# Products of the identity ahead of TensorE's long waits, in a four-stage hybrid block

## The edit

At named places of PE's program, n products of the 128x128 f32 identity by itself are written to a PSUM bank that nothing reads at that time. There are 157: 91 in stage 1, 26 in the slots of the first FFN stage, 13 at its end, 5 at the end of the attention and 22 in the second FFN stage. The tables in the diff give the counts of each slot. In the FFN slots the wait for the emptied turn buffer (hqT) moves ahead of the wait for the quantised rows (hq), so that the products stand between the two. No wait is dropped and no other work is changed.

```diff
--- before.py
+++ after.py
@@ -226,6 +226,12 @@
             "inv": sb("inv", [P, 2, D // FP4_BLOCK]), "magic": sb("magic", [P, 2, D]), "xq": sb("xq", [P, 2, D])}
 
 
+def keep_streaming(nc, mem, out, n):
+
+    for _ in range(n):
+        nc.tensor.matmul(out, mem["ident"][:, :], mem["ident"][:, :], start=True, stop=True)
+
+
 def in_slots(slot, first, end, unroll=2):
 
     for t in range(first, end):
@@ -240,6 +246,8 @@
     HK = -(-INNER // P)
     tail = INNER - (HK - 1) * P
     HALF = INNER // 2
+    idle_before_x = {0: 6}
+    idle_before_h = {1: 11, 2: 2, tiles - 1: 7} if attention else {1: 11, 2: 2, tiles: 3}
     x = mem["x"]
     with ExitStack() as ctx:
         done = front.done
@@ -721,12 +729,13 @@
                     project(up_ps, wuT, 1 - p, 0)
                 project_turn_rows(t, 0)
                 if there(t - 1):
+                    if t - 1 >= 1:
+                        pe.wait_ge(done["hqT"], t - 1)
+                    keep_streaming(nc, mem, hT_ps[:, 0, :], idle_before_h.get(t, 0))
                     if in_parts(t - 1):
                         pe.wait_ge(done["hq_left"], 1)
                     else:
                         pe.wait_ge(done["hq"], t)
-                    if t - 1 >= 1:
-                        pe.wait_ge(done["hqT"], t - 1)
                     for k in range(HK):
                         if in_parts(t - 1) and k == 4:
                             last.then_inc(done["h_turned_left"], 1)
@@ -735,6 +744,7 @@
                         last = nc.tensor.transpose(hT_ps[0:rows, k, :],
                                                    hq[:, 1 - p, k * P:k * P + rows], ident[:, :])
                     last.then_inc(done["h_turned"], 1)
+                keep_streaming(nc, mem, up_ps[:, 1, 0:P], idle_before_x.get(t, 0))
                 if there(t + 2):
                     pe.wait_ge(done["xq"], t + 3)
                     if t + 2 >= 1:
@@ -802,6 +812,9 @@
             enter(pe)
             in_slots(slot, front.READY - 4, last_slot)
             in_slots(tail_slot, last_slot, tail_end)
+            if proj:
+                pe.wait_ge(attention["done"]["unit_max"], 6)
+                keep_streaming(nc, mem, unit_banks[5][:, 0:P], 13)
 
 
 
@@ -822,6 +835,11 @@
 MADE = 8
 
 DEEP = 3
+
+IDLE_MATMULS = {(-1, "x"): 14, (0, "v"): 4, (0, "level 2"): 3, (0, "x"): 3, (0, "level 4"): 3,
+                (1, "level 2"): 6, (1, "level 64"): 7, (1, "level 4"): 3, (2, "level 2"): 5, (2, "level 64"): 9,
+                (CHUNKS - 2, "level 8"): 9, (CHUNKS - 1, "level 8"): 5, (CHUNKS, "output"): 5,
+                (CHUNKS + 1, "output"): 12, (CHUNKS + 1, "out"): 3}
 
 
 
@@ -1622,6 +1640,11 @@
         def _(pe):
             mm = nc.tensor.matmul
 
+            def idle(t, place):
+
+                bank = u_ps[:, 0, 0, :] if (t, place) == (2, "level 2") else bank7[:, 0:P]
+                keep_streaming(nc, mem, bank, IDLE_MATMULS.get((t, place), 0))
+
             def turn_x(j, p):
 
                 pe.wait_ge(done["xn"], j + 1)
@@ -1795,32 +1818,40 @@
                     scores(t, p, 0)
                 if last:
                     outputs(t - 2, p_last)
+                idle(t, "v")
                 if nxt:
                     project_v(t + 1, p_next)
                 if late:
                     scores(t - 1, p_late, 5)
                 for n in before:
                     turn_weights(n)
+                idle(t, "level 2")
                 if now:
                     scores(t, p, 1)
                 if there(t - 3):
                     project_output(t - 3, (t - 3) % DEEP)
                 if last and hands_on(t - 2):
                     state_sums(t - 2, p_last)
+                idle(t, "level 64")
                 if late:
                     scores(t - 1, p_late, 6)
+                idle(t, "x")
                 if there(t + 2):
                     turn_x(t + 2, (p + 2) % DEEP)
                 if nxt:
                     project_gate(t + 1, p_next)
+                idle(t, "level 4")
                 if now:
                     scores(t, p, 2)
                 if there(t + 2):
                     project_qk(t + 2, (p + 2) % DEEP)
+                idle(t, "level 8")
                 if now:
                     scores(t, p, 3)
+                idle(t, "output")
                 if last:
                     turn_output(t - 2, p_last)
+                idle(t, "out")
                 if t - 2 == tiles - 1:
                     project_output(t - 2, p_last)
                 if late and hands_on(t - 1):
@@ -2419,7 +2450,10 @@
                         scores(m + 1, hh)
                 while units:
                     next_unit()
+            pe.wait_ge(done["unit_max"], len(UNITS))
+            keep_streaming(nc, mem, MX[:, 2, 0:P], 2)
             turn_half(len(PHASES) - 1)
+            keep_streaming(nc, mem, MX[:, 2, 0:P], 3)
             turn_output(HALF_TILES)
             for c in range(HALF_TILES, TILES_B):
                 if c + 1 < TILES_B:
```

## The program it belongs to

```python
x = tokens                                   # 8 x 1024 x 256, one row of 1024 tokens per core
x = x + gated_linear_attention(layernorm(x)) # stage 1
x = x + ffn(layernorm(x))                    # stage 2
x = x + rope_causal_attention(layernorm(x))  # stage 3, 16 heads of 16
x = x + ffn(layernorm(x))                    # stage 4, same weights as stage 2

def gated_linear_attention(x):               # 2 heads of 128
    q, k, v = silu(x @ wq), sigmoid(x @ wk), x @ wv
    f = 1 - k
    theta = cumsum(sign(f - 0.5)) * PI
    qr, kr = concat(q*cos(theta), q*sin(theta)), concat(k*cos(theta), k*sin(theta))
    for t in tokens:                         # S is the state
        S = S * f[t] + outer(kr[t], v[t]);  o[t] = (qr[t] * scale) @ S
    return layernorm_w(o * sigmoid(x @ wg1 @ wg2)) @ wo

def ffn(x):                                  # 256 -> 704 -> 256
    return fp4(silu(fp4(x) @ fp4(wg).T) * (fp4(x) @ fp4(wu).T)) @ fp4(wd).T
# fp4: blocks of 16, scaled by the largest / 6 and rounded to the FP4 grid
```

## The kernel as it stood

| what | value |
|---|---|
| time before, median of 3 runs | 559.21 us |
| the profiled execution's own time | 557.33 us |
| its span, slowest core | 555.5 us |
| granted TensorE clock, mean of that core | 0.938 |
| PE, DVE, ACT, POOL busy | 85%, 75%, 46%, 47% |
| the clock's shortfall (1 less the granted clock, times the stretch), 0 to 180 us | 22.3 us |
| 180 to 320 us | 5.1 us |
| 320 to 460 us | 1.7 us |
| 460 us to the end | 5.3 us |
| PE's waits: for the normalised rows (L1633, three times, longest 7.9 us) | 12.8 us |
| PE's waits: for the quantised hidden rows (L735, seven times) | 11.7 us |
| PE's waits: for POOL's and DVE's score operands (L1674) | 14.8 us |

### One profiled run, no edit

How to read it: one execution, slowest core, us unless ns; L and a number is a source line. 1 busy time by engine, 2 the same in 40 slices (tenths; PEclk the granted TensorE clock), 3 DMA queues, 4 the chain that set the end, 5 groups by cost and what they waited for, 6 DMA issues and landing times.

```text
span 555.5 us, 8955 instructions; the slowest of 8 cores (552.8 to 555.5 us)
## 1 busy us (share of the span) xinstructions
PE 472.2 (85%) x2994; PEld 310.9 (56%) x2994; DVE 416.7 (75%) x951; ACT 256.9 (46%) x592; POOL 261.5 (47%) x397
## 2 busy tenths in 40 slices
PE   3586688887885878999899779999999987879996
PEld 3465677776774555665565545444544325556664
DVE  0888989998576689976548878996768532888964
ACT  3533557565253211223578546567577773212111
POOL 3478989999643375675844103000000120566441
PEclk9877799998697989999899989999999998989998
DMA  7920000000001100000000000000000000000000
GB/s 204 293 50 1 1 2 1 2 1 1 1 0 40 39 0 2 0 1 0 1 0 2 2 2 2 2 2 1 1 2 2 2 2 0 0 11 10 19 11 28
DMA packets 8126, 10.27 MB, mean 18 GB/s; under 512 B 969, under 2 KB 7634, under 8 KB 8018
## 3 DMA queue, kind: packets, MB, share of 16 engines
q1 hardware_dynamic: 8082, 9.71, 6.6%
HBM read 8.60 MB, written 1.05 MB: 17 GB/s over the span
## 4 chain that ended last, share of the span: by engine, by line
PE 52%; DVE 20%; POOL 15%; issue 7%; ACT 4%; DMA 0%; DVEq 0%; POOLq 0%; ACTq 0%
PE att_OT_ps L2349 6%; PE ffn_shared_ps L768 5%; PE att_ST L2332 5%; PE att_MX L1931 4%; PE ffn_up_ps L651 4%; PE ffn_gate_ps L651 3%; PE gla_z_ps L1732 3%; POOL gla_kk L1334 3%; POOL gla_ks L1335 3%; DVE att_maxes L2172 3%; POOL gla_prod L1317 2%; PE ffn_hT_ps L735 2%; POOL att_QT L1363 2%; PE gla_score_ps L1674 2%; PE ffn_gate_ps L669 2%
## 5 line engine op out<-in xcount | busy, mean ns | idle before, releaser
L2286 ACT ACTIVATE att_PT<-att_ST 128x512 f32<-128x512 f32 (+3 forms) x192 | 83.1, 495 | 32.2 <-PE att_ST L2335 23.6
L2172 DVE TENSOR_REDUCE att_maxes<-att_MX 128x1 f32<-128x512 f32 (+3 forms) x141 | 83.6, 655 | 15.7 <-PE att_MX L1934 9.6
L206 POOL TENSOR_SCALAR front_rstd<-front_mv 128x1 f32<-128x1 f32 x16 | 8.2, 511 | 142.5 <-DVE front_mv L200 142.4
L2332 PE MATMUL att_ST<-att_QT,att_KT 128*128 128x512 bf16 (+3 forms) x192 | 60.7, 328 | 2.7 <-ACT att_PT L2286 2.1
L1931 PE MATMUL att_MX<-att_KT,att_QT 128*128 128x512 bf16 (+3 forms) x176 | 54.6, 338 | 0.5 <-DVE att_maxes L2172 0.2
L768 PE MATMUL ffn_shared_ps<-wdT,ffn_hqT 128*128 128x256 f32 x192 | 51.0, 410 | 1.4 <-ACT ffn_hqT L608 0.9
L768 PEld LDWEIGHTS ffn_shared_ps<-wdT,ffn_hqT 128*128 128x128 f32 x192 | 36.1, 200 | 16.1 <-issue 7.3
L651 PE MATMUL ffn_up_ps<-wuT,ffn_xqT 128*128 128x352 f32 x128 | 44.9, 475 | 0.0
L591 ACT ACTIVATE ffn_silu<-ffn_gate_ps 128x704 f32<-128x704 f32 x16 | 12.1, 757 | 70.1 <-PE ffn_gate_ps L651 63.2
L651 PE MATMUL ffn_gate_ps<-wgT,ffn_xqT 128*128 128x352 f32 x128 | 43.4, 483 | 1.1 <-ACT ffn_xqT L614 1.1
L1674 PE MATMUL gla_score_ps<-gla_qq,gla_kk 128*128 128x64 f32 x160 | 30.0, 312 | 15.6 <-DVE gla_att L1110 7.4
(11 more groups left out here) (272 smaller groups left out, 1222.9 us busy)
## 6 DMA issues: line engine op xcount, KB each, us to landing
att_KT<-const_fills SPq DMA_DIRECT2D x1, 1024.0 KB, 11.5
att_QT<-const_fills SPq DMA_DIRECT2D x1, 1024.0 KB, 7.3
out<-x_all SPq DMA_DIRECT2D x8, 128.0 KB, 1.7
x_all<-x SPq DMA_DIRECT2D x1, 768.0 KB, 9.5
att_QT<-L_ffn_w_down SPq DMA_DIRECT2D x1, 704.0 KB, 10.3
att_QT<-L_ffn_w_gate SPq DMA_DIRECT2D x1, 640.0 KB, 6.9
att_QT<-L_ffn_w_up SPq DMA_DIRECT2D x1, 640.0 KB, 8.6
gla_mask<-const_level_masks SPq DMA_DIRECT2D x1, 448.0 KB, 9.1
```

Source lines behind the costliest of these rows:

```text
L2172: VE.tensor_reduce(unit_maxima(maxes, u), unit_part(MX[:, u % UNIT_RING, :], u), AX.X, ALU.max).then_inc(done["unit_max"], 1)
L2286: A(PT[:, m % 2, hh, cs:QHALF], ST[:, (GROUP * m + hh) % SCORE_RING, cs:QHALF], ACT.Exp, scale=SCALE_B).then_inc(done["exp"], 1)
L2332: last = mm(ST[:, n % SCORE_RING, cs:QHALF], KT[:, h, kt * P:(kt + 1) * P], QT[:, qh, h, cs:QHALF], start=True, stop=not diag)
```

## Measured

The edit saved 3.0% of the run time.

The kernel takes 541.00 us against 558.87 us before, medians of 4 runs each: a ratio of 0.9704, 95% interval 0.9686 to 0.9722, which is faster by 17.9 us. The profiled execution's slowest core spans 539.1 us.

The account below looks back on a forecast made before the run. No single engine bounds the kernel: PE holds 52% of the chain, and its clock falls to half after waits. Path gains of 21 us less about 6 taken back leave 15, so 544 us, from 537 to 554.

Parts of the forecast that it names:

- The mechanism: In PE's waits: products keep PE busy so the clock may stay up; the clock's shortfall over the span is 34 us.
- Products in a wait are free, beyond it they aren't: 157 products, about 0.25 us each, 40 us in all, ahead of PE's waits; they cost nothing where the wait is longer.
- way to a slower kernel: Waits shrink, 13 us of products fall on the path, most dips stay: about 566 us; slower by over 2%: 0.03.
- four blocks of the q and k projection in the first 73 us: Four z blocks in the first 73 us give 1.6 us each, 6.4 us.
- 4 us for 135 to 150: The stretch 135 to 150 gives 4 us of its shortfall, as DVE and POOL bind behind it.
- 3.5 for 173 to 183: The stretch from 173 to 183 us gives 3.5 us.
- the shorter dips behind it and the end: Five short stretches at about 200, 270, 325, 464 and 490 give 1 us each; the end gives 1.7.
- its 21: Gain counted on the path over all the named stretches, before anything is taken back: 21 us.
- overruns and dips that stay: Products that overrun their waits and dips that stay take back about 6 us, which leaves 15.

## Afterwards

### Why the prediction was right

The forecast was 544 us, from 537 to 554, and faster by over 2%; measured were 541.0 us, 3.2% (17.9 us) below 558.87. The mechanism was right. Four sizes in its sum were off, and that they nearly cancel is in part luck.

**The main cause: the identity products keep TensorE's clock at its upper level through the waits, and PE's own work behind the waits no longer runs at half pace.** The mean granted clock of the slowest core goes from 0.938 to 0.994. It was at two levels in the stretches read, 0.50 (1.2 GHz) and 1.00 (2.4 GHz), and before the change it fell to the lower behind PE's long waits. Sixteen records of the q and k projection that took 3.67 us at the low level take 2.03 after the change. With the products left out and the moved waits kept, the kernel took 558.72 us, and 558.41 without any of the change: the reordering gives nothing. With the same 157 products cut to 32 by 32 they fill 15 us of the waits in place of 41, the clock is 0.962 to 0.977 and the time 549.55 us: half of the gain. The Trainium skill (TensorE: Matmul & The Clock Gate, "What's actually happening") says that the array is throttled by default and that activity releases the throttle. This case's traces agree: at one place in the first stage a wait of 2.61 us was followed by a clock of 0.54 for 140 to 150 us, and with nine products in it by 1.00.

**Products in a wait are free, beyond it they aren't: right.** The forecast put a product at 0.25 us and all of them at 40 us; groups of nine to fourteen take 0.24 to 0.25 us a product, and all groups together fill 41 us of PE's time. In 11 of 26 groups no wait is left behind the products, so the change's counts are at the edge. Each product made twice brings the clock to 0.996 to 1.000 and the time to 556.35 us, where the kernel before took 558.36 in the same series, so 2.0 us of the gain are left. The forecast's way to a slower kernel was a third of the products on the path, with most dips staying: 566 us. The doubled kernel shows its first half, work pushed onto the path, without its second: almost no dips stayed, and it still ended below the kernel before.

**Where the gain arises: the stages right, three sizes wrong.** The forecast counted 6.4 us for four blocks of the q and k projection in the first 73 us, 1.6 each. The traces have the first score behind the 2.61 us wait at 135.6 us before and at 132.4 after, so this first stretch gave 3.2 us and not 6.4. Of the 3.2 us missing, 0.5 is a misreading: the fourth of these blocks took 3.12 us before and not 3.67, so it could give only 1.1. Another 0.4 is that the slowest core of the changed kernel began the projection that much later. About 1.6 is one dip that stays on six of the eight cores, behind a wait of 2.00 us at 50.3 us that has no products: cores 0 to 3, which have it in full, take 107.3 to 107.4 us from the first start of the projection's records to the last, while cores 4 and 6, which have no dip in this stage, take 105.7 and 105.8. What is left is some 0.7 us. Products that overrun can hold it, or DVE and POOL, which are busy for 9.4 to 9.9 of every 10 us from 70 to 130; no run takes that apart.

The forecast then counted 4 us for 135 to 150 and 3.5 for 173 to 183, 7.5 together. The gain from the score to the first gate product of the FFN is 6.6 us, and the dip that began at 173 ran on into these gate products: they took 4.1 us up to the first up product before and take 2.5 after, 1.6 less. That is 8.2 us. For the shorter dips behind it and the end the forecast counted 6.7 us; the traces give 5.0, once the 1.6 is booked where it belongs, and with the later stages' products alone the kernel gained 5.2.

**What is taken back: mis-sized.** The forecast took 6 us off its 21 for overruns and dips that stay. Its terms add up to 20.6 us; the traces' spans lie 16.4 apart, so 4.2 was missing there: 3.2 in the first stretch and 1.7 behind 183 us, less 0.7 that the stretch between gave more. By the medians, 17.9 us apart, 2.7 was missing. So less came off than the 6 us, for reasons that were in part others than the two named, and that is why the kernel came out 3 us faster than 544. With the first stage's products alone the kernel gained 12.5 us, with the later stages' alone 5.2, together 17.7: neither gives back what the other won.

### What to carry to other kernels

Look at the granted clock by stretches before looking at busy shares: the shortfall added up over the span was 34 us here, all but 3.4 us of it went, and the kernel gained 17.9 us, about half. A likely reason is that half-pace work costs less than its length where PE isn't what the end waits for (PE held 52% of the chain); no run tests it. Place the products ahead of waits for another engine's work, and count them so that a little wait is left behind them; no run tried fewer of the full ones, but too many were tried: doubled, they cost almost the whole gain while the clock read 1.00, so the clock alone can't tell whether the filling is right. The wait left behind each group, in brackets in the timeline, can.

### What was not expected of the hardware

The same wait makes the clock fall on one core and not on another. In the changed kernel core 0 and core 6 both wait 2.00 us at the same instruction. The timelines of core 0 and of core 6:

```profile
52.26 0.66 PE L1697 MATMUL gla_score_ps<-gla_qq,gla_kk 128*128 128x64 f32 x2 [2.00 <-DVE gla_qs L1110]
```

```profile
50.56 0.41 PE L1697 MATMUL gla_score_ps<-gla_qq,gla_kk 128*128 128x64 f32 x2 [2.00 <-DVE gla_qs L1110]
```

On core 0 the pair behind it takes 0.66 us, on core 6 it takes 0.41. Core 6 keeps 1.000 over its whole span and ends at 535.7 us, the others at 537.0 to 539.1 with 0.994 to 0.997. Not all of this difference is the dip: core 6 came to the end of this wait at 50.56 us and core 0 at 52.26, 1.7 us later, and the dip cost core 0 about as much again. Nor does it belong to the core: in the next execution of the same kernel core 2 has 1.000 and core 6 has 0.997.

So the length of one wait doesn't settle whether the clock falls. In the kernel with the small products, on its slowest core, it stayed at 1.00 behind waits of 2.55 us (at 18.2 us) and 1.99 us (at 195.3), and fell behind waits of 2.66 us (at 170.3) and 1.93 us (at 133.2). In the kernel with every product twice, four of the cores have a short dip at 313 to 319 us, on core 7 behind waits of only 1.21 and 1.32 us. What else decides it, no run here tests.

The recorded clock isn't the pace at the very start. The first block of the q and k projection takes 3.67 us before and 3.76 after, in a stretch whose granted clock is given as 1.00, where every later block at 1.00 takes 2.03 to 2.05. The transfers into the core don't explain it: the DMA engines are as busy at the second block of the changed kernel (a share of 0.99, against 0.97), and it takes 2.05 us. The idle time ahead of the first instruction seems to have lowered the pace without a record of it; no run tested that, and the change can't reach it.
